# Attention with values two key blocks behind the scores, a third probability buffer, the output copy on ScalarE and the expert rows on GpSimd

**Profiler page.** How to read it: one execution, slowest core, us unless ns; L and a number is a source line. 1 busy time by engine, 2 the same in 40 slices (tenths; PEclk the granted TensorE clock), 3 DMA queues, 4 the chain that set the end, 5 groups by cost and what they waited for, 6 DMA issues and landing times. The chain is left out here.

```text
span 1808.1 us, 35172 instructions
## 1 busy us (share of the span) xinstructions
PE 1652.4 (91%) x11320; PEld 1006.2 (56%) x11323; DVE 1154.0 (64%) x1699; ACT 850.2 (47%) x1616; POOL 328.8 (18%) x526
## 2 busy tenths in 40 slices
PE   5897999999997999696999799999999999998988
PEld 5564666666665789543999344444444444444435
DVE  5762222222222577585665789999999899998863
ACT  3411222222222332343444177777777777776772
POOL 0002222222222343004630101111111111111100
PEclk9999999999998999798999599999999999999999
DMA  5621111111112121375743434444444444445524
GB/s 179 233 81 35 44 44 46 46 44 46 44 46 80 47 61 55 115 263 206 201 142 110 91 61 79 79 79 79 79 79 79 79 79 79 79 90 99 127 70 136
DMA packets 108621, 167.82 MB, mean 93 GB/s; under 512 B 23013, under 2 KB 72293, under 8 KB 108141
## 3 DMA queue, kind: packets, MB, share of 16 engines
q1 hardware_dynamic: 90588, 132.39, 28.5%
q0 software_dynamic: 10512, 28.72, 6.8%
q10 hardware_dynamic: 7424, 5.35, 0.9%
HBM read 119.45 MB, written 46.42 MB: 92 GB/s over the span
## 5 line engine op out<-in xcount | busy, mean ns | idle before, releaser
L1809 ACT ACTIVATE prob<-ps_attn 128x512 f32<-128x512 f32 x1024 | 556.0, 595 | 235.1 <-PE ps_attn L1735 162.3
L1839 DVE TENSOR_REDUCE top<-ps_attn 128x2 f32<-128x1024 f32 x512 | 601.1, 1219 | 65.2 <-PE ps_attn L1704 33.3
L1728 PE MATMUL ps_attn<-q_stack,k_stack 54*128 54x512 f32 (+3 forms) x1408 | 261.2, 412 | 42.7 <-ACT prob L1809 16.2
L1728 PEld LDWEIGHTS ps_attn<-q_stack,k_stack 54*128 54x128 f32 x1408 | 119.0, 186 | 309.8 <-ACT prob L1809 262.7
L1748 PE MATMUL ps_attn<-prob,v_stage 128*32 128x512 f32 x2048 | 276.0, 611 | 2.6 <-DVE o_stage L1889 2.6
L1704 PE MATMUL ps_attn<-k_stack,q_stack 52*128 52x512 f32 (+3 forms) x1408 | 217.2, 385 | 16.7 <-DVE top L1839 6.1
L1008 DVE TENSOR_TENSOR hidden<-silu,ps_routed 128x512 f32<-128x512 f32 x71 | 48.8, 687 | 210.8 <-PE ps_routed L929 210.8
L1704 PEld LDWEIGHTS ps_attn<-k_stack,q_stack 52*128 52x128 f32 x1408 | 130.4, 194 | 39.3 <-DVE top L1839 23.3
L929 PE MATMUL ps_routed<-wg,rows_t 128*128 x284 | 135.6, 600 | 0.9 <-ACT rows_t L972 0.5
L938 PE MATMUL ps_routed<-wd,hidden_t 128*128 x568 | 134.3, 379 | 1.0 <-DVE hidden_t L1013 1.0
L929 PE MATMUL ps_routed<-wu,rows_t 128*128 x284 | 133.4, 592 | 0.0
(11 more groups left out here) (287 smaller groups left out, 2453.6 us busy)
## 6 DMA issues: line engine op xcount, KB each, us to landing
k_stack<-k_dram SPq DMA_DIRECT2D x192, 128.0 KB
y_rows_dram<-y_rows SPq DMA_DIRECT2D x71, 128.0 KB, 1.7
xn_rows_dram<-xn_stage SPq DMA_DIRECT2D x64, 128.0 KB, 1.7
wi_raw<-in_wi SPq DMA_DIRECT2D x8, 1024.0 KB, 5.3
wo_raw<-in_wo SPq DMA_DIRECT2D x8, 1024.0 KB
q_dram<-qk_part SPq DMA_DIRECT2D x16, 512.0 KB, 3.5
k_dram<-qk_part SPq DMA_DIRECT2D x16, 512.0 KB, 3.5
q_stack<-q_dram SPq DMA_DIRECT2D x64, 128.0 KB
```

The source lines that it names most:

```text
L1728: last = T.matmul(ps[:, banks[h], a - half * 512:b - half * 512], ks[s][tile, side, kb * P:(kb + 1) * P].bitcast(F22), qs[s][tile, a:b].bi ...
L1809: nc.scalar.activation(prob[kb % 2][:, c, :], ps[:, SCORE_BANKS[u % 3], :], ACT.Exp, scale=UNIT[c % 2]).then_inc(exp_ready, 1)
L1839: V.reduce_max(top[:, half, :, qb], ps[:, 2 * half:2 * half + 2, :], AX.X).then_inc(s1_read, 1)
```

**Starting point.**

- median of 3 runs: 1819.23 us (1813.68 to 1820.24)
- the profiled execution's own time, and its span: 1809.93 us, 1808.1 us
- attention stage: first and last exponential: at 1029.7 us and 1778.1 us of the span
- busy over the span: PE, DVE, ACT, POOL: 1652.4, 1154.0, 850.2, 328.8 us
- exponential (ACT, 128x512): x1024, 595 ns mean
- maximum (DVE, 128x1024): x512, 1219 ns mean
- values matmul records (PE): x2048, 611 ns mean

**Reference program.**

```python
scores = jnp.einsum('bqhd,bkhd->bhqk', q, k) / math.sqrt(head_dim)
scores = scores + slopes[None, :, None, None] * bias[None, None]   # bias = -|i - j|
probs = jax.nn.softmax(scores, axis=-1)
out = jnp.einsum('bhqk,bkhd->bqhd', probs, v).reshape(B, L, D)
attn = out @ Wout + bout
y = jnp.einsum('gtec,egch->gth', combine, expert_out)   # two expert rows a token, weighted by gates
x = x + attn + y
```

**Modification.**

`values` runs two key blocks behind the scores instead of one, and between the two halves of a key block's scores; the `first` units come after the second half. There are three probability buffers instead of two. The three banks of scores are used in one ring over all pairs (before, the ring began anew in each pair). The copy of a pair's output moves from VectorE to ScalarE, into the next pair's second key block. GpSimd, which gathered the expert rows, now also weights and adds them. The queue's load of later stacks waits for the pair's last exponential, not for its last `values`. The late output rows reuse two query stacks, and the loops of ScalarE and GpSimd are unrolled.

```diff
+    BEHIND, PROBS, ADD_AT = 2, 3, 4
-        prob = [m.sb(f"prob{n}", [P, 4, 512]) for n in range(2)]
+        prob = [m.sb(f"prob{n}", [P, 4, 512]) for n in range(PROBS)]
-        part = m.sb("moe_part", [P, D])
+        part = [m.sb(f"moe_part{k}", [P, D]) for k in range(2)]
-        late_rows = m.sb("late_rows", [P, HC, SEQ])
+        late_rows = [qs[c][:] for c in range(HC)]
...
# SyncE, three places
-                sp.wait_ge(pv_done, p * QT + QT + 2)
+                sp.wait_ge(exp_ready, p * SCORES + SCORES + EXP_BASE)
                 load(p + RING, s)
                 store(p, s)
...
# GpSimd
+            def add_expert_rows(t, s):
+                for k in range(2):
+                    pool.wait_ge(gathered[k][s], t // 2 * 16 + 16)
+                    nc.gpsimd.tensor_scalar(part[k][:], rows[k][s][:], route["gate"][:, column(t, k)], None, ALU.mult).then_inc(weighted, 1)
+                pool.wait_ge(weighted, 2 * t + 2)
+                nc.gpsimd.tensor_tensor(part[0][:], part[0][:], part[1][:], ALU.add).then_inc(first_added, 1)
+                pool.wait_ge(first_added, t + 1)
+                tile = X[:, bass.ds(t, 1), :].rearrange("p o d -> p (o d)")
+                nc.gpsimd.tensor_tensor(tile, tile, part[0][:], ALU.add).then_inc(rows_used, 1)
+                pool.wait_ge(rows_used, t + 1)
+
+            gather(0, 0)
+            for p in range(PAIRS):
+                if p + 1 < PAIRS:
+                    gather(p + 1, (p + 1) % 2)
+                    pool.wait_ge(pv_done, p * QT + PROBS)
+                    stage(p + 1, (p + 1) % 2)
+                pool.wait_ge(pv_done, p * QT + ADD_AT + PROBS)
+                add_expert_rows(p, p % 2)
...
# TensorE
             def score_free(p, u):
 
-                before = u - 3 if u >= 3 else (-2, -1, -3)[u]
-                return p * SCORES + before + 1 + EXP_BASE
+                return p * SCORES + u - len(SCORE_BANKS) + 1 + EXP_BASE
...
-                banks = [SCORE_BANKS[(u + h) % 3] for h in range(2)]
+                banks = [SCORE_BANKS[(p * SCORES + u + h) % 3] for h in range(2)]
...
-                        last = T.matmul(ps[32 * c:32 * c + 32, 6, :], vs[s % 2][:, h, kb, :], prob[kb % 2][:, c, :],
+                        last = T.matmul(ps[32 * c:32 * c + 32, 6, :], vs[p % 2][:, h, kb, :], prob[n % PROBS][:, c, :],
...
                 second(p, s, kb, 0)
+                if p * QT + kb >= BEHIND:
+                    values(p * QT + kb - BEHIND)
+                second(p, s, kb, 1)
                 for d, u in ahead(kb, more):
                     if u == 0:
                         pe.wait_ge(stack_loaded[(p + d) % RING], ((p + d) // RING + 1) * STACK_LOADS)
                     first(p + d, (p + d) % RING, u)
-                second(p, s, kb, 1)
...
                 for kb in range(QT):
                     scores(p, s, kb, more)
-                    if kb > 0:
-                        values(p, s, kb - 1)
-                        if p == PAIRS - 1:
-                            out_tile(kb - 1)
-                    elif p > 0:
-                        values(p - 1, (p - 1) % RING, QT - 1)
-            values(PAIRS - 1, (PAIRS - 1) % RING, QT - 1)
+                    if kb > 0 and p == PAIRS - 1:
+                        out_tile(kb - 1)
+            for n in range(PAIRS * QT - BEHIND, PAIRS * QT):
+                values(n)
...
# ScalarE
+            def keep_output(p):
+                act.wait_ge(pv_done, p * QT + QT + PROBS)
+                act.wait_ge(o_stored[p % 2], (p // 2) * STORES + STORES)
+                nc.scalar.copy(osb[p % 2][:], ps[:, 6, :]).then_inc(o_read, 1)
+
+            for p in range(PAIRS):
                 for kb in range(QT):
+                    n = p * QT + kb
                     for c in range(4):
+                        if c == 2 and kb == BEHIND - 1 and p > 0:
+                            keep_output(p - 1)
                         if c % 2 == 0:
+                            act.wait_ge(s2_done, 2 * n + c // 2 + 1)
                         if c == 0:
+                            act.wait_ge(pv_done, reusable(n))
+                        nc.scalar.activation(prob[n % PROBS][:, c, :], ps[:, SCORE_BANKS[(4 * n + c) % 3], :], ACT.Exp,
                                              scale=UNIT[c % 2]).then_inc(exp_ready, 1)
+            keep_output(PAIRS - 1)
...
# VectorE: add_expert_rows and keep_o are gone, with their calls
-                add_expert_rows(p, s % 2)
...
-                    keep_o(j * RING + s, s)
...
-                dve.wait_ge(rows_used, 2 * u + 4)
+                dve.wait_ge(rows_used, 2 * u + 2)
```

More of the change, by code:

```diff
@@ L1501, in attention @@
         gathered = [m.gather_sems(f"moe_gathered{k}_", 2) for k in range(2)]
-        first_added, rows_used = m.sem("moe_first_added"), m.sem("moe_rows_used")
+        weighted, first_added, rows_used = m.sem("moe_weighted"), m.sem("moe_first_added"), m.sem("moe_rows_used")
         ps = stack.enter_context(nc.psum_tensor("ps_attn", [P, 8, 512], F32))
@@ L1583, in load_late_rows @@
                     r0 = EARLY * D + c * P
-                    sp.dma_start(late_rows[a:b, c, :], o_dram[r0 + a:r0 + b, :]).then_inc(late_loaded[n], 16)
+                    sp.dma_start(late_rows[c][a:b, :], o_dram[r0 + a:r0 + b, :]).then_inc(late_loaded[n], 16)
             def load_late_inverse(n):
@@ L1648, in _, with column @@
             stage(0, 0)
+            def column(t, k):
+                return bass.ds(t + t // TG * TG + k * TG, 1)
             def gather(t, s):
-                pool.wait_ge(rows_used, t + 1)
                 for k in range(2):
-                    last = nc.gpsimd.tensor_copy(ids[k][s][:], route["dest"][:, bass.ds(t + t // TG * TG + k * TG, 1)])
+                    last = nc.gpsimd.tensor_copy(ids[k][s][:], route["dest"][:, column(t, k)])
                 last.then_inc(ids_ready, 1)
@@ L1694, in _ @@
             pe.wait_ge(first_tables, FIRST_TABLES)
-            pe.sem_inc(pv_done, 2)
+            pe.sem_inc(pv_done, PROBS)
             def first(p, s, u):
@@ L1737, in second, with values @@
                 last.then_inc(s2_done, 1)
-            def values(p, s, kb):
-                n = p * QT + kb
+            def values(n):
+                p, kb = n // QT, n % QT
                 pe.wait_ge(exp_ready, n * 4 + 4 + EXP_BASE)
@@ L1799, in _ @@
             act.sem_inc(exp_ready, EXP_BASE)
-            def body(p, s, turn, more=2):
+            act.sem_inc(o_read, 1)
+            def keep_output(p):
[3 more added lines that the diff above has]
+            for p in range(PAIRS):
                 for kb in range(QT):
+                    n = p * QT + kb
                     for c in range(4):
-                        u = kb * 4 + c
+                        if c == 2 and kb == BEHIND - 1 and p > 0:
+                            keep_output(p - 1)
                         if c % 2 == 0:
-                            act.wait_ge(s2_done, (p * SCORES + u) // 2 + 1)
+                            act.wait_ge(s2_done, 2 * n + c // 2 + 1)
                         if c == 0:
-                            act.wait_ge(pv_done, reusable(p * QT + kb))
-                        nc.scalar.activation(prob[kb % 2][:, c, :], ps[:, SCORE_BANKS[u % 3], :], ACT.Exp,
+                            act.wait_ge(pv_done, reusable(n))
+                        nc.scalar.activation(prob[n % PROBS][:, c, :], ps[:, SCORE_BANKS[(4 * n + c) % 3], :], ACT.Exp,
                                              scale=UNIT[c % 2]).then_inc(exp_ready, 1)
-            over_pairs(act, body)
+            keep_output(PAIRS - 1)
             for u in range(OUT_UNITS):
@@ L1821, in _ @@
             dve.sem_inc(s1_read, 2)
[L1822 to L1834, removed]
             def maximum(p, u):
@@ L1876, in divide_late @@
                 for c, a, b in parts:
-                    last = V.tensor_tensor(inv[EARLY][a:b, c, :], late_rows[a:b, c, :], inv[EARLY][a:b, c, :], ALU.mult)
+                    last = V.tensor_tensor(inv[EARLY][a:b, c, :], late_rows[c][a:b, :], inv[EARLY][a:b, c, :], ALU.mult)
                 last.then_inc(o_ready, 1)
@@ L1917, in _ @@
                     divide_late(0, ((0, 0, P), (1, 0, P - 2 * HD)))
-                keep_o(p, s)
             add_out(2)
```

**Effect.** Run time went down by 1.5%.

The changed kernel takes 1789.26 us (median of 4 runs, 1787.98 to 1791.60) beside 1817.85 us for the kernel before: ratio 0.9847, 95% interval 0.9833 to 0.9860, so 28.6 us less. The profiled execution of the changed kernel took 1791.6 us (span 1789.8 us).

What follows compares the result with a forecast made beforehand. The prediction took the loop through the transfer queue as the bound, with TensorE next: 43 us from the pairs and 3 us from the last pairs, so 1819 minus 46 gives 1773 us, range 1750 to 1800.

Steps and rivals of the forecast that it cites:

- The sum: Whole kernel: pair from 22.84 to about 21.4 us, 1.4 us times 31 is 43 us, plus 3 us in the last pairs.
- The queue is the bound, and an earlier release takes it off the path.: Attention stage: transfer queue's loop takes 22.84 us a pair; freeing it by the last exponential comes 3.5 us earlier.
- TensorE becomes the limit, at about 21.4 us a pair.: Attention pairs: TensorE, busy 189.26 of over 200 us, limits next; pair falls from 22.84 to about 21.4 us.
- With values between the halves, the scores no longer wait for ScalarE.: Within a key block: the values product's 1.06 us cover the 0.54 us exponential that the second half waits for.
- 3 us for the last pairs: Last pairs, where TensorE waits for ScalarE in each step: an estimated 3 us more gain.
- Moving the copy and the expert rows is off the path.: VectorE (181.38 of 200 us) is relieved, ScalarE (151.30) and GpSimd (24.20) have room; no gain counted.
- The way to a slower kernel: Values between halves delays second half's scores, ScalarE starves, each of 256 steps grows 0.15 us: about 1858 us; slower: chance 0.05.

**Why the prediction was right in direction and its gain too large.**

The prediction was 1773 us, 46 us less, and 28.6 us came. The main cause of the gain: a pair of heads was held by three loops of nearly equal length, and the change shortened all three. The loop through the transfer queue held it at 22.94 us, the loop of scores and ScalarE's exponentials at 22.86 us, and VectorE's work between two pairs at 22.45 us; the pair then stopped at 22.05 us. There the loop of scores, exponential, scores and values, now 2.76 us a key block on average, holds it again for the most part. The pairs account for about 25 us of the gain, the end of the kernel for about 5 us. The runs that add the parts to the kernel before one by one show it (each ratio is to the kernel before, measured beside that run):

| kernel | us a pair | us | ratio to before |
|---|---|---|---|
| before | 22.94 | 1817.85 | |
| queue freed by the last exponential | 22.86 | 1814.38 | 0.9988 |
| and ScalarE's loop unrolled | 22.46 | 1806.80 | 0.9948 |
| and one ring of score banks | 22.45 | 1804.77 | 0.9925 |
| and the expert rows on GpSimd | 22.05 | 1794.0 | 0.9875 |
| the whole change | 22.05 | 1789.26 | 0.9847 |

That 1789.26 us lies within the forecast 1750 to 1800 us is in part luck. The sum rested on the queue's release and on TensorE as the next limit; the release alone gave nothing clear of the noise, and two gains that the sum did not name, the unrolled loop of ScalarE and the expert rows taken off VectorE, came in its place with 0.40 us a pair each.

Point by point:

- **The queue is the bound, and an earlier release takes it off the path.** Right as a reading of the chain, and wrong as a gain: with that release alone the queue left the chain, and the kernel took 1814.38 us beside 1814.87 us. The chain names one loop; another of the same length stood behind it and was not looked for. In the whole change the release is needed all the same: with it put back to the values product, the changed kernel took 1835.8 us (one run).
- **TensorE becomes the limit, at about 21.4 us a pair.** This is the step that failed, and the term that was mis-sized: 1.4 us a pair were forecast, 0.89 us measured. TensorE's busy share rose to 97% (194.87 of 200 us), yet with 1.04 us of its matmuls taken out of a pair the pair stayed at 22.05 us. The busy share looked like a limit and was not one; by the chain of waits the loop through ScalarE was. The Trainium skill, "Perfetto Trace Analysis", section "Identifying the Most-Contended Engine", says that the busy share of matmuls is not a good measure of how close TensorE is to its roofline, the most that it could do. This case's runs agree in so far as 21.50 us busy and 20.46 us busy gave the same length.
- **With values between the halves, the scores no longer wait for ScalarE.** It did not come out so. With three banks, each half's scores (two banks) need one that the half before has just filled. The change moved the wait from the second half to the next first half: its scores still wait for the third exponential, and values, scores, exponential and scores add up to the 2.77 us of a key block. The place of the product gained something only in the last pair, which has no maxima to compute: 3.79 us a key block became 3.02 us there, for six key blocks, and the end 5.2 us shorter. With values put back after both halves such a key block took 3.79 us again. The forecast had 3 us for the last pairs.
- **Moving the copy and the expert rows is off the path.** Wrong for the expert rows. Once queue, ScalarE's loop and the break in the ring of banks were out of the way, VectorE, at 20.7 us busy of 22.45 us, held the pair, and giving the 0.96 us of expert rows to GpSimd took 0.40 us from each pair and about 10 us from the kernel (ratio 0.9925 to 0.9875). That VectorE has room on average is no proof: its work stood between two maxima that TensorE waited for.
- **Unnamed in the prediction: ScalarE's loop.** The description of the change only mentions it as an unrolled loop. Unrolling it brought 0.40 us a pair (22.86 to 22.46 us): the first exponential of each key block started 0.12 us after its scores before and 0.03 us after, and this gap lay on the loop of scores, exponential, scores and values.
- **GpSimd as a neighbour.** The moved rows did not slow VectorE: its maximum took 1219 ns before and 1220 ns after. The Trainium skill, "GPSIMD Engine Reference", section "Key points", says that the two engines share their ways to SBUF, with contention for VectorE instructions that have two inputs there or run in a mode that uses both ports. The maxima read one input from PSUM, and the trace agrees with it for those.
- **The way to a slower kernel** was that the delay of the second half's scores would starve ScalarE. It did not occur: a key block fell from 2.87 to 2.76 us on average. What starves ScalarE is the opposite order together with the copy on ScalarE: with values after both halves in the changed kernel, it sat idle 1.13 us a pair, a pair took 23.31 us, about a third of the pairs took 24.5 us or more at a lowered clock, and the kernel took 1839.57 us (one run).

Left open: what the copy on ScalarE and the third buffer give by themselves was not tried; with the other parts in, the pair was 22.05 us without them. How the last 0.40 us divide between the single ring of banks and the moved expert rows is open too: the rows were moved only with the ring in. The ring alone shortened one step of a pair by 0.35 us and VectorE took as much back, so it may well be needed. That the two waits in a row inside a loop cause the 0.12 us is argued from the code; only the unrolling was measured.

**What to carry to other kernels.**

A chain of waits shows the loop that came last, not the one just behind it: before forecasting what the removal of a bound gives, walk every loop that closes once per round (here queue, exponentials and maxima) and add it up; the gain goes only as far as the next longest. Here removing the first loop alone gave a ratio of 0.9988. A busy share, of TensorE or of an engine with room, tells neither that it is the limit nor that it is off the path. Gaps of a tenth of a microsecond between an arrival and the start count when they lie on a loop of 256 steps.

**What the runs showed of the hardware.**

- ScalarE, running a loop, started an exponential 0.12 us after the scores where it had two waits ahead of it, and 0.04 us after where it had one. With the loop unrolled it was 0.03 us behind two waits.
- A wait of TensorE can cost about as much again in its clock. In the changed kernel, maxima that landed late, when the inverse rows were being loaded, stopped it for 3.82 us, and the granted clock then fell to its lower level, 1.2 GHz (0.50 from 1666 to 1674 us); the pair took 29.05 us at a mean clock of 0.82. Timeline and windows:

```profile
1666.11 0.79 PE L1742 MATMUL ps_attn<-q_stack,k_stack 54*128 54x512 f32 x2 [3.82 <-DMA q_stack<-neg_top_t]
...
1667.02 1.93 PE L1762 MATMUL ps_attn<-prob,v_stage 128*32 128x512 f32 x8
```

```profile
1654.04:1683.09 29.05, 25.06 (x218) 11.37 (x216) 19.48 (x21) 17.96 (x34) 6.10 (x10) 0.82 0.58 115
...
1668.00:1670.00 2.00, 2.00 (x14) 0.92 (x8) 0.00 (x0) 0.50 (x2) 0.00 (x0) 0.50 1.08 150
```

  The values product takes 1.93 us there instead of 1.06 us, and TensorE is busy 25.06 us in that pair instead of 21.50 us. Shorter waits came before the lower level too: in the changed kernel TensorE waited 1.51 and 0.62 us between 1618 and 1621 us, for a maximum that came behind a reciprocal of 3.34 us on VectorE, and the granted clock was 0.50 from 1622 to 1630 us. Every kernel here has one to three pairs of over 25 us after 1600 us, the one before too.
